# A sandwich of four transformer sublayers: first row maxima moved into the mixture's last steps, first attention units moved between batch 1's projections, PSUM banks dealt out anew

### What is the reference?

```python
# f of sublayer 2
base_out = einsum('bsd,od->bso', x, W_base) + b_base
weights = sparsemax(einsum('bsd,ed->bse', x, W_router) + b_router)
h = einsum('bsd,edr->bser', x, lora_A)
out = base_out + einsum('bser,bse,ero->bso', h, weights, lora_B)
# f of sublayer 3: 32 query heads of 16, one shared key and value head
qkv = hidden_states @ Wqkv
q, k, v = split(qkv)                       # q: (b, s, 32, 16), k and v: (b, s, 16)
scores = einsum('bqhd,bkd->bhqk', q, k) * d ** -0.5
scores = where(causal, scores + alibi, -1e30)
probs = softmax(scores, axis=-1)
attn = einsum('bhqk,bkd->bqhd', probs, v).reshape(B, S, H)
out = attn @ Wo
```

### Which lines change?

It places the same work elsewhere in the three queues and changes no operation. (1) Batch 0's six projections stand one place earlier, (5, 4) to (6, 4) instead of (6, 0) to (7, 0), in bank 2; batch 1's use bank 7; before, both used bank 5. The mixture's ring moves from banks 2 to 4 to banks 3 to 5, the row maxima's from banks 0 and 1 to banks 0 and 5, the scores' from banks 2 to 5 to banks 3, 4, 1 and 2. (2) The row maxima begin at place (7, 4) with three groups; step 8 takes 6, 4, 3, 3 and 2 groups instead of 0, 2, 2, 2 and 2, step 9 takes 5, 3, 3, 3 and 3 instead of 3, 3, 3, 3 and 4. VectorE takes those of a step's first place one by one between the parts of its layernorm work instead of all behind it. (3) Each of batch 1's projections carries five groups instead of six. (4) The first two units (the first query tile) follow batch 1's third and fifth projection and carry no groups. Calls that only change from `ring_p` to `ring_p(key)` are left out below, as marked.

```diff
--- before.py
+++ after.py
@@ -297,7 +297,7 @@
         ring_lora = Ring(S, "lora", banks(4, 2, 2), range(4, N_HU))
 
         ring_d = Ring(S, "down", banks(0, 2), range(TT))
-        ring_b = Ring(S, "mix", banks(2, 3), range(TT))
+        ring_b = Ring(S, "mix", banks(3, 3), range(TT))
         STEPS_B = TT + 2
         small_tiles = []
         for s in range(STEPS_B):
@@ -307,10 +307,14 @@
         ring_s = Ring(S, "small", banks(6, 2), small_tiles)
 
         proj = [[("k", b)] + [("q", j, b) for j in range(KC)] + [("v", b)] for b in range(HF)]
-        ring_p = Ring(S, "proj", banks(5, 1), proj[0] + proj[1])
+        ring_ps = [Ring(S, "proj0", banks(2, 1), proj[0]), Ring(S, "proj1", banks(7, 1), proj[1])]
+
+        def ring_p(key):
+
+            return ring_ps[key in proj[1]]
+
         proj_split = [key for p in proj for key in p if key[0] != "v"]
-        proj_at = {(6, i): [proj[0][i]] for i in range(5)}
-        proj_at[7, 0] = [proj[0][5]]
+        proj_at = {at_: [key] for at_, key in zip(((5, 4), (6, 0), (6, 1), (6, 2), (6, 3), (6, 4)), proj[0])}
 
 
         def max_heads(tt):
@@ -329,9 +333,12 @@
             return 2 * units[u][0] + units[u][1]
 
         max_groups = [(tt, h) for tt in range(TT) for h in range(0, HEADS, max_heads(tt))]
-        places = [((TT, i), 2) for i in range(1, 5)] + [((TT + 1, i), 4 if i == 4 else 3) for i in range(5)]
-        places += [(("p", i), 6) for i in range(len(proj[1]))]
-        places += [(("u", u, i), 1) for u in range(NU) for i in range(4)]
+        AMONG = (2, 4)
+        N_AMONG = len(AMONG)
+        places = [((TT - 1, 4), 3)] + list(zip([(TT, i) for i in range(5)], (6, 4, 3, 3, 2)))
+        places += list(zip([(TT + 1, i) for i in range(5)], (5, 3, 3, 3, 3)))
+        places += [(("p", i), 5) for i in range(len(proj[1]))]
+        places += [(("u", u, i), 1) for u in range(N_AMONG, NU) for i in range(4)]
         max_at, turn_at, max_tiles = {}, {}, []
         done, late = 0, []
         for place, room in places:
@@ -343,8 +350,8 @@
             max_tiles += [(tt, "t") for tt in turn_at[place]]
             late += [(tt, done) for tt, h in max_at[place] if h + max_heads(tt) == HEADS]
         assert done == len(max_groups) and not late
-        ring_max = Ring(S, "max", banks(0, 2), max_tiles)
-        ring_sc = Ring(S, "score", banks(2, 2, 2), [(u, half) for u in range(NU) for half in range(2)])
+        ring_max = Ring(S, "max", banks(0, 1) + banks(5, 1), max_tiles)
+        ring_sc = Ring(S, "score", banks(3, 1, 2) + banks(1, 1, 2), [(u, half) for u in range(NU) for half in range(2)])
         ring_pv = Ring(S, "pv", banks(6, 1), range(2 * TT))
         ring_pt = Ring(S, "pt", banks(7, 1), range(2 * TT))
...
                 ring_max.wait_full(act, (tt, "t"))
@@ -827,11 +834,8 @@
                     take_projection(key)
                 minus_max_all((s, 4))
 
-            for i, key in enumerate(proj[1]):
-                take_projection(key)
-                minus_max_all(("p", i))
-
-            for u in range(NU):
+            def probs(u):
+
                 if u >= 2:
                     if ends(u - 2):
                         ring_pv.wait_full(act, group(u - 2))
@@ -844,6 +848,14 @@
                                          ACT.Exp).then_inc(ring_sc.free(key), 1)
                 for i in range(4):
                     minus_max_all(("u", u, i))
+
+            for i, key in enumerate(proj[1]):
+                take_projection(key)
+                minus_max_all(("p", i))
+                if i in AMONG:
+                    probs(AMONG.index(i))
+            for u in range(N_AMONG, NU):
+                probs(u)
 
             def a_high(tt):
...
 
@@ -1129,8 +1141,8 @@
                 V.tensor_reduce(MX[:, tt, h:h + g], ring_max.at(key)[:, 0:g * w].rearrange("p (g w) -> p g w", g=g),
                                 AX_X, ALU.max).then_inc(ring_max.free(key), 1)
 
-            def row_maxima(place):
-                for key in max_at.get(place, []):
+            def row_maxima(place, first=0, count=HEADS):
+                for key in max_at.get(place, [])[first:first + count]:
                     row_max(*key)
 
             V.memset(V1[:, :, HD:HD + 1], 1.0).then_inc(S("v1_ones"), 1)
@@ -1144,10 +1156,12 @@
                 if has_c:
                     ring_b.wait_full(dve, c)
                     moments("B", "y", c, ring_b.at(c))
+                row_maxima((s, 0), 0, 1)
                 if has_a:
                     norm("A", "y", a)
                 if has_c:
                     norm("B", "y", c)
+                row_maxima((s, 0), 1, 1)
                 if has_a:
                     ring_d.wait_read(dve, a)
                     add_residual("A", a, YN)
@@ -1156,12 +1170,13 @@
                     ring_b.wait_read(dve, c)
                     add_residual("B", c, YN_B)
                     moments("C", "x", c, X[:, c, :])
+                row_maxima((s, 0), 2, 1)
                 if has_a:
                     norm("B", "x", a)
                 if has_c:
                     norm("C", "x", c)
                 split_projections(proj_at.get((s, 0), []))
-                row_maxima((s, 0))
+                row_maxima((s, 0), 3)
                 if has_a:
                     t_low("B", a, ring_s, ("TB", a))
...
                             max_scores(*g)
@@ -1434,7 +1449,8 @@
                 key = (tt, h)
                 if h == 0 and tt == 0:
                     pe.wait_ge(S("masks"), 3)
-                    ring_d.wait_all_free(pe)
+                    ring_d.wait_read(pe, TT - 2)
+                    ring_b.wait_read(pe, TT - 3)
                 if h == 0 and tt % 4 == 0:
                     pe.wait_ge(S(f"qx{b}"), 16 * ((2, 1)[b] + 4 + 16))
                 ring_max.wait_free(pe, key)
@@ -1572,14 +1588,8 @@
 
             for t in range(4, TT):
                 ring_s.wait_read(pe, ("TC", t))
-            for i, key in enumerate(proj[1]):
-                project(key, max_at["p", i])
-                max_transposes(("p", i))
-            pe.wait_ge(S("piece"), NW)
-            ring_b.wait_all_free(pe)
-            ring_p.wait_all_free(pe)
-            ring_s.wait_all_free(pe)
-            for u in range(NU + 2):
+            def unit(u):
+
                 if u < NU:
                     tt = units[u][0]
                     if units[u][1:] == (0, 0):
@@ -1592,6 +1602,21 @@
                     weigh(u - 1)
                 if ends(u - 2):
                     turn(group(u - 2))
+
+            ring_s.wait_all_free(pe)
+            pe.wait_ge(S("piece"), NW)
+            for i, key in enumerate(proj[1]):
+                project(key, max_at["p", i])
+                max_transposes(("p", i))
+                if i == AMONG[0]:
+                    ring_d.wait_all_free(pe)
+                    ring_b.wait_all_free(pe)
+                    ring_ps[0].wait_all_free(pe)
+                if i in AMONG:
+                    unit(AMONG.index(i))
+            ring_ps[1].wait_all_free(pe)
+            for u in range(N_AMONG, NU + 2):
+                unit(u)
 
             ring_max.wait_all_free(pe)
             ring_sc.wait_all_free(pe)
```

More of the change, by code:

```diff
@@ L585, in _ @@
                         i = proj_split.index(key)
-                        ring_p.wait_read(sp, key)
+                        ring_p(key).wait_read(sp, key)
                         for half in range(2):
@@ L751, in take_projection @@
             def take_projection(key):
-                ring_p.wait_full(act, key)
+                ring_p(key).wait_full(act, key)
                 if key[0] == "v":
@@ L757, in take_projection @@
                     nc.scalar.activation(V1[:, 4 * key[1]:4 * key[1] + 4, 0:HD],
-                                         ring_p.at(key)[:, 0:4 * HD].rearrange("p (t d) -> p t d", d=HD), ACT.Copy,
-                                         scale=1 / WSCALE).then_inc(ring_p.free(key), 1)
+                                         ring_p(key).at(key)[:, 0:4 * HD].rearrange("p (t d) -> p t d", d=HD), ACT.Copy,
+                                         scale=1 / WSCALE).then_inc(ring_p(key).free(key), 1)
                     return
@@ L763, in take_projection @@
                     act.wait_ge(S(f"qk_out{i % 2}"), 32 * (i // 2))
-                high(QK_OUT[i % 2][0], ring_p.at(key), (HD ** -0.5 if key[0] == "k" else 1.0) / WSCALE, S("proj_high"))
+                high(QK_OUT[i % 2][0], ring_p(key).at(key), (HD ** -0.5 if key[0] == "k" else 1.0) / WSCALE, S("proj_high"))
             def minus_max(tt):
@@ L1084, in split_projection @@
                 if key[0] == "k":
-                    low(QK_OUT[i % 2][1], ring_p.at(key), HD ** -0.5 / WSCALE, QK_OUT[i % 2][0], ring_p.free(key))
+                    low(QK_OUT[i % 2][1], ring_p(key).at(key), HD ** -0.5 / WSCALE, QK_OUT[i % 2][0], ring_p(key).free(key))
                 else:
-                    low(QK_OUT[i % 2][1], ring_p.at(key), 1 / WSCALE, QK_OUT[i % 2][0], ring_p.free(key))
```

(11 more changed lines are left out.)

### What did one profiled run look like?

How to read it: one execution, slowest core, us unless ns; L and a number is a source line. 1 busy time by engine, 2 the same in 40 slices (tenths; PEclk the granted TensorE clock), 3 DMA queues, 4 the chain that set the end, 5 groups by cost and what they waited for, 6 DMA issues and landing times.

```text
span 897.8 us, 10669 instructions
## 1 busy us (share of the span) xinstructions
PE 754.3 (84%) x4094; PEld 350.4 (39%) x4094; DVE 583.3 (65%) x1010; ACT 472.4 (53%) x640; POOL 4.7 (1%) x11
## 2 busy tenths in 40 slices
PE   0132898999999869999858799999977999999996
PEld 0110333444444334544444334433323444444443
DVE  7689966898885337573577776667766545544433
ACT  5989978999993324442330154554643333333322
POOL 2000000000000000000000000000000000000000
PEclk9999998999999989999976999999988999999999
DMA  9942422234230401141502550000250000000000
GB/s 248 167 100 83 125 71 70 71 122 124 72 93 1 177 14 47 48 72 47 100 1 26 112 128 3 2 1 1 95 188 1 1 12 12 12 1 13 13 12 23
DMA packets 25778, 56.35 MB, mean 63 GB/s; under 512 B 4944, under 2 KB 13104, under 8 KB 23552
## 3 DMA queue, kind: packets, MB, share of 16 engines
q1 hardware_dynamic: 25728, 55.68, 23.9%
HBM read 51.34 MB, written 4.33 MB: 62 GB/s over the span
## 4 chain that ended last, share of the span: by engine, by line
PE 67%; DVE 17%; ACT 7%; issue 4%; DMA 3%; SPq 1%; DVEq 0%; ACTq 0%
PE psum L1303 43%; PE psum L1443 3%; DVE arena L1129 3%; PE psum L1562 3%; PE psum L1480 3%; PE psum L1407 3%; DVE arena L922 3%; ACT arena L667 2%; PE psum L1547 2%; DVE arena L902 2%; DMA arena<-in_codes_attn 2%; PE psum L1294 2%; ACT arena L653 2%; PE psum L1464 1%; PE psum L1444 1%
## 5 line engine op out<-in xcount | busy, mean ns | idle before, releaser
L1303 PE MATMUL psum<-arena 128*128 128x512 f16 (+3 forms) x2096 | 417.3, 359 | 27.4 <-DVE arena L922 14.2
L1303 PEld LDWEIGHTS psum<-arena 128*128 128x128 f16 x2096 | 190.9, 99 | 250.8 <-issue 22.6
L667 ACT ACTIVATE arena<-arena 128x1024 f32<-128x1024 f32 x174 | 170.2, 1048 | 8.6 <-DVE arena L941 8.5
L1129 DVE TENSOR_REDUCE arena<-psum 128x1 f32<-128x512 f32 (+3 forms) x176 | 108.1, 638 | 45.8 <-PE psum L1444 44.0
L843 ACT ACTIVATE arena<-psum 128x1024 f32<-128x1024 f32 x80 | 80.5, 1023 | 65.2 <-PE psum L1549 32.8
L653 ACT ACTIVATE arena<-psum 128x512 f16<-128x512 f32 (+1 forms) x74 | 39.7, 559 | 103.6 <-PE psum L1407 50.4
L1278 DVE TENSOR_TENSOR arena<-arena 128x512 f32<-128x512 f32 x56 | 38.8, 692 | 82.5 <-ACT arena L883 81.8
L922 DVE SCALAR_TENSOR_TENSOR arena<-psum,arena 128x512 f16<-128x512 f32 (+1 forms) x74 | 46.2, 643 | 61.0 <-ACT arena L653 60.8
L883 ACT ACTIVATE arena<-psum,arena 128x512 f32<-128x512 f32 x64 | 42.9, 682 | 73.6 <-PE psum L1303 70.6
L1443 PE MATMUL psum<-arena 80*128 80x128 f16 (+3 forms) x256 | 71.8, 320 | 10.8 <-DVE arena L1129 8.2
L653 ACT ACTIVATE arena<-arena 128x512 f16<-128x512 f32 (+5 forms) x68 | 62.3, 953 | 31.0 <-DVE arena L1057 17.6
(11 more groups left out here) (97 smaller groups left out, 673.1 us busy)
## 6 DMA issues: line engine op xcount, KB each, us to landing
arena<-in_w_e SPq DMA_DIRECT2D x8, 1024.0 KB, 4.9
arena<-in_codes_gu SPq DMA_DIRECT2D x14, 512.0 KB, 7.2
arena<-in_codes_attn SPq DMA_DIRECT2D x8, 512.0 KB, 13.2
arena<-in_x SPq DMA_DIRECT2D x4, 1024.0 KB, 8.0
arena<-q_half SPq DMA_DIRECT2D x32, 128.0 KB, 4.3
arena<-in_scales_gu SPq DMA_DIRECT2D x14, 256.0 KB
arena<-in_codes_down SPq DMA_DIRECT2D x7, 512.0 KB, 6.1
arena<-in_scales_down SPq DMA_DIRECT2D x14, 256.0 KB
```

The source lines that it names most:

```text
L667: nc.scalar.activation(WB[n % 8], WB[n % 8], ACT.Prelu, bias=bias, scale=scale, alpha=slope).then_inc(S("line"), 1)
L1129: V.tensor_reduce(MX[:, tt, h:h + g], ring_max.at(key)[:, 0:g * w].rearrange("p (g w) -> p g w", g=g), AX_X, ALU.max).then_inc(ring_max.fr ...
L1303: ins = mm(dst, l, r, start=(i == 0), stop=(i == len(pairs) - 1))
```

### What were the times without the change?

| what | value |
|---|---|
| median of three runs | 898.88 us (898.25 to 899.89) |
| profiled execution, its own time | 899.59 us |
| profiled execution, span | 897.8 us |
| TensorE (PE) busy | 754.3 us, 84% |
| VectorE (DVE) busy | 583.3 us, 65% |
| ScalarE (ACT) busy | 472.4 us, 53% |

### What was predicted before the run?

Where the change acts, it took the kernel to go from TensorE-bound to a chain between VectorE and ScalarE and back. 7 us later, less 7.8 and 1 us back, about -1.8 us: 897.0 us, between 892 and 903.

### What happened to the run time?

Change in run time: +0.69%.

The changed kernel takes 906.55 us (median of eight runs, 902.71 to 907.56) against 899.23 us before: ratio 1.0069, 95% interval 1.005 to 1.0089, slower. Beside the later experiments it took 905.59 us against 900.33 us, ratio 1.0053 (1.0027 to 1.0079); the first four experiments were measured together, against 900.73 us before. The execution whose trace is read here took 903.21 us with a span of 901.4 us, 3.6 us more than the span of before; its time lies near the lower end of the kernel's spread.

The account below looks back on a forecast made before the run.

Parts of the forecast that it names:

- its balance of cost and payback: Around batch 1's projections: start about 7 us later, 7.8 us back behind it, up to 1 us more from the clock.
- Projections start about 7 us later: Mixture's last two steps: about 4 us by the transposes, about 4 us more from third and fourth groups; last step nets 1.
- The transposes that I had placed 4 us later: First wait's chain: two gaps filled, but three reductions ahead of it and three within it, about 4 us by the transposes.
- Behind that 7.8 us come back: From batch 1's projections on: units 0 and 1 no longer hold TensorE 7.95 us, and six fewer groups save about 1.3.
- two waits of 1.49 us as covered: Between batch 1's projections: the two units' matrix products, about 4.5 us, cover two waits for the projection bank, leaving 1.5 us.
- Up to 1 us back from a fuller stretch and its clock: Fuller stretch keeps the granted clock up, down to 0.6 in one slice before; up to 1 us back.
- Nothing happens ahead of step 7's end: The forecast sum has no term for this part: new banks and batch 0's earlier projections get no cost.
- The other side, about 903 us if the third groups of each place stall TensorE and its half clock lasts: Projections would start 12 us later, time about 903 us; chance of slower by over 0.2% given as 0.30.

Follow-up runs that it names:

- the first four experiments: Banks and earlier projections alone, 904.79 us; changed kernel without units between projections, 909.31 us; with early maxima taken back, 905.27 us; with a third bank, 894.95 us.

### Why the kernel became slower, and where the prediction went wrong

The prediction was 897.0 us, in the range 892 to 903, with faster as the likeliest; the kernel took 906.55 us instead of 899.23. The forecast was wrong in direction and the range too narrow. The steps that failed are its balance of cost and payback, which it put at 7 us of delay against 7.8 to 8.8 us got back and which came out as 8.0 against 6.4, and what it put at nothing: the new bank layout and the earlier placement of batch 0's projections, which alone make the kernel 4.1 us slower.

**Main cause.** Fourteen more groups of row maxima run before batch 1's projections, and they pass through a ring of two PSUM banks. TensorE's queue puts their products ahead of work that the mixture's chain needs, and from the third group of a place on it has to wait for VectorE, which has layernorm parts or the sparsemax to do first. In the trace the stretch from step 7's end to batch 1's projections grew from 37.57 to 45.53 us, with 14.1 us of waits for a row-maximum bank. With a third bank alone, the same groups in the same places and the same order on VectorE, the stretch took 39.38 us, these waits fell to 5.7 us, and the kernel took 894.95 us, 0.61% less than the kernel before. So the early maxima lose through the depth of the ring; by 1.8 us the stretch is still longer than before, and that is the most that can be put to VectorE's added reductions on balance. Without any unit between the projections, the early maxima through two banks made the kernel 4.5 us slower (909.31 us against 904.79 us with the maxima where they had been, measured together). With the units between the projections the same step back gained only 1.3 us (905.27 us), since eight groups then moved into the later units and TensorE waited 3.6 us for the last query tile's maxima and ran at half clock behind that.

**The second cause** was not in the prediction: with only the banks dealt out anew and batch 0's projections one place earlier, no early maxima and no units between projections, the kernel already took 904.79 us against 900.73 us, 4.1 us more. This is nearly as large a loss as that of the early maxima, and only part of it is placed. One piece is batch 0's v projection, which moved from behind 31 full-width products of the down projection to right behind a 1.31 us wait for the single projection bank, which nothing covers there. The kernel before has that wait too, 1.30 us, ahead of the last q projection, so that at full clock steps 6 and 7 took only 0.4 us more (46.39 us, three times, against 45.99). In the other three of the six traces with the v projection in its new place the granted clock also fell to half behind it for some 4 us, worth 1.2 to 1.7 us more (47.61, 47.87 and 48.06 us). With the v projection put back alone there was neither the wait nor the fall, the two steps took 44.32 us, and the kernel took 902.31 us against 905.59 us beside it: 3.3 us less. Of this the traces show 2.1 in the two steps, 1.7 of them gained over the kernel before, which has the wait as well.

**Point by point.** Against a forecast of -1.8 us the trace has +3.6 us of span. Of the 5.4 us between them, 1.9 lie before step 7's end, 2.0 between that and the projections (8.0 against 7, less up to 1 for the clock), 1.4 in what came back behind, 0.1 later.

- *Projections start about 7 us later*: the mechanism, two banks that tie TensorE to VectorE, was right, and its cost was put too low; the stretch from step 7's end grew by 8.0 us in the first trace and by 8.7 in the second. Counted from the start of the trace the projections begin 9.9 us later (493.68 against 483.83 us). The transposes that I had placed 4 us later came 5.5 us later by the clock of the trace, 3.7 us later when counted from step 7's end.
- *Behind that 7.8 us come back*: 6.4 us did. I took two waits of 1.49 us as covered, 3 us. Before, the five waits for the projection bank sum to 6.7 us (5.2 for k and q, 1.5 for v), after the three that are left to 4.7 us: 2.0 us covered, since one remaining wait grew from 0.70 to 1.49 us and one to 1.71. The rest, eight groups out of units 0 and 1 and six out of the projections, had been put at 4.8 us and gave 4.4. With all units behind the projections the kernel took 909.31 us, so that the part did pay, about 3 us, covered waits and a fall of the clock that it avoids together.
- *Up to 1 us back from a fuller stretch and its clock*: it didn't come. The groups did fill the two long waits, but with short bursts between waits of up to 3.07 us, and the granted clock was 0.72 over 45 us instead of 0.70 over 37: 25 us at half clock instead of 22, by 2 x (1 - clock) x length.
- *Nothing happens ahead of step 7's end*: the prediction has no term for it. I read the new banks and the earlier placement of batch 0's projections as neutral and never looked at what stands before the last of them. The first trace is 1.9 us late there, 0.3 of it before the H of step 5; over the whole kernel the runs put this part at 4.1 us.
- *The other side, about 903 us if the third groups of each place stall TensorE and its half clock lasts*: its time is that of the traced execution (903.21 us), but not its sum. It had the projections start 12 us later and 7.8 us come back; they started 9.9 us later and 6.4 us came back. Two errors cancel there, so that the number fits by luck, and the median lies 3.3 us above it.

**What stays open.** The median lies 3.3 us above the execution of the first trace, and both traces of the changed kernel are of executions below it (spans of 901.4 and 903.3 us); where an execution of 907 us loses the rest isn't shown. Of the 4.1 us that the banks and the earlier projections alone cost, the trace, of an execution with 4.3 us more span, places 0.4 us in steps 6 and 7, 0.6 behind them and 2.3 in a fall of the clock behind batch 1's v projection; the new banks without the earlier projections, and these in the old bank, were not run. The third bank also gained 1.0 us behind the stretch that it was meant for, which isn't explained. How often the clock falls at each such place was not counted.

### What carries over to other kernels?

Work that is moved into an engine's wait must be able to run there without the engine that is on the critical chain: count the buffers between the two against the number of items placed at one point, and look for a buffer that is free at that time before placing more items than the ring holds. Here up to six groups stood at one place with two banks, and a third bank turned a loss of 7 us into a gain of 6; a fourth was not tried. And when a block of work moves by one place, look at what its last item now stands behind, and don't take a new bank layout for neutral: here these two alone cost 4.1 us.

### What did the runs show of the hardware?

- TensorE's granted clock fell to half (1.2 of 2.4 GHz) without a long wait right before it: in the changed kernel behind a wait of 1.31 us and 48 matmuls of 16 columns (431 to 435 us), and with the banks and earlier projections alone behind a wait of 1.49 us and narrow matmuls among wider ones (515 to 522 us). At the first of these places the same program's second trace shows full clock. The Trainium skill, "TensorE: Matmul & The Clock Gate", section "A second HAM failure mode: psum-queue depth-cycling", describes a kernel whose clock goes to and fro between the two levels because it idles briefly and often between groups of matmuls, cycling through PSUM banks. The trace of steps 8 and 9 fits that, with row maxima cycling through two banks and the clock at half for about 25 of 45 us, in three falls; that the cycling is the cause isn't shown, since the kernel before, with a wait of 6.34 us and one of 4.72 us there, was at half clock for about 22 of 37 us.
- The two levels show plainly in the spacing of products of 512 columns: 432.78, 433.21 and 433.64 us, 0.43 us apart, at half clock, and 0.21 to 0.22 us apart at 0.38 us each at full. The Trainium skill, same page, section "Wait — 56ns, not 53.3ns?", gives 426.7 and 215.7 ns, and the trace agrees.
- A low clock and a long stretch needn't go together: with the third bank the stretch from step 7's end to batch 1's projections had as low a granted clock (0.70 against 0.72) and was 6.2 us shorter. What the half clock cost in either isn't shown.
